# A DeepFM kernel: 384 single-row fetches divided anew between SyncE and ScalarE

### What is the reference?

```python
# x_num (512, 13), x_cat (512, 26) row numbers, K = 64, HIDDEN = [1024, 512, 256]
lin = bias + x_num @ w_num + lin_cat[fid, x_cat].sum(axis=1)
vn = x_num[:, :, None] * v_num[None, :, :]
vc = v_cat[fid, x_cat]                       # 26 embedding rows for each of 512 samples
v = jnp.concatenate([vn, vc], axis=1)
sum_v = v.sum(axis=1)
interactions = 0.5 * (sum_v * sum_v - (v * v).sum(axis=1)).sum(axis=1, keepdims=True)
deep_in = jnp.concatenate([x_num, vc.reshape(vc.shape[0], -1)], axis=1)
h = jax.nn.relu(deep_in @ W1 + b1)           # 1677 -> 1024
h = jax.nn.relu(h @ W2 + b2)                 # -> 512
h = jax.nn.relu(h @ W3 + b3)                 # -> 256
return lin + interactions + h @ Wo + bo
```

### Which lines change?

SyncE takes 312 rows: nine blocks of 32 and one of 24. ScalarE takes the other 72, loads 24 places at a time (three loads), and issues the rows in groups: 4, 4, 4 in the last part of tile 1; 3, 3, 3, 3 and 4, 4, 4 in tile 2; 3, 3, 3, 3 and 12, 12 in tile 3. In tile 3 the second group of 12 stands just ahead of the two `x_high` of the last chunks.

```diff
--- before.py
+++ after.py
@@ -50,8 +50,8 @@
 LATE = [(2, 2 * LATE_CHUNK + 1), (3, 2 * LATE_CHUNK + 1), (3, 2 * LATE_CHUNK)]
 LATE_TILES = [2, 3]
 
-SP_ROWS = 2 * P + STACK
-ACT_BURST = 4
+SP_ROWS = 2 * P + 56
+ACT_LOAD = 24
 
 ACT_CHUNKS = CHUNKS + 4
 LATE_FIELDS = [2 * LATE_CHUNK, 2 * LATE_CHUNK + 1]
@@ -273,7 +273,7 @@
             sp.dma_start(raw[:, 3, :], weights[3]).then_inc(raw_in[3], 16)
             sp.wait_ge(late_ready, 1)
             for n0 in range(0, SP_ROWS, STACK):
-                for k, number in enumerate(late_numbers(sp, n0, STACK)):
+                for k, number in enumerate(late_numbers(sp, n0, min(STACK, SP_ROWS - n0))):
                     late_row(sp, n0 + k, number)
 
             by_rows = out.rearrange("(t b) o -> t (b o)", b=P)
@@ -404,12 +404,14 @@
                 if c == 8:
                     numeric_squares()
 
-            late = iter(range(SP_ROWS, len(LATE) * P, ACT_BURST))
-
-            def rows_by_act():
-                n0 = next(late)
-                for k, number in enumerate(late_numbers(act, n0, ACT_BURST)):
-                    late_row(act, n0 + k, number)
+            def numbers_by_act(k):
+                n0 = SP_ROWS + k * ACT_LOAD
+                return iter(enumerate(late_numbers(act, n0, ACT_LOAD), n0))
+
+            def rows_by_act(numbers, count):
+                for _ in range(count):
+                    n, number = next(numbers)
+                    late_row(act, n, number)
 
             hidden1_relu(0)
             x_high(1, 0)
@@ -428,27 +430,39 @@
             hidden2_relu(0)
             squares(1, 3)
             hidden2_high(0)
+            numbers = numbers_by_act(0)
             for j in range(4, GROUPS):
-                rows_by_act()
+                rows_by_act(numbers, 4)
                 squares(1, j)
-                rows_by_act()
 
             for t in range(2, TILES):
                 hidden1_relu(t - 1)
                 hidden1_high(t - 1, 0)
                 hidden1_high(t - 1, 1)
-                rows_by_act()
+                rows_by_act(numbers, 3)
                 squares(t, 0)
                 hidden2_relu(t - 1)
                 hidden2_high(t - 1)
-                for j in range(1, GROUPS - 2):
-                    rows_by_act()
-                    squares(t, j)
-                    rows_by_act()
-                for c in (CHUNKS - 2, CHUNKS - 1):
-                    if t == LAST:
-                        x_high(t, c)
-                    squares(t, c // 2)
+                rows_by_act(numbers, 3)
+                squares(t, 1)
+                rows_by_act(numbers, 3)
+                squares(t, 2)
+                rows_by_act(numbers, 3)
+                numbers = numbers_by_act(t - 1)
+                squares(t, 3)
+                rows_by_act(numbers, 4 if t < LAST else 12)
+                squares(t, 4)
+                if t < LAST:
+                    rows_by_act(numbers, 4)
+                    squares(t, 5)
+                    rows_by_act(numbers, 4)
+                    squares(t, 6)
+                else:
+                    rows_by_act(numbers, 12)
+                    x_high(t, 11)
+                    squares(t, 5)
+                    x_high(t, 12)
+                    squares(t, 6)
 
 
             act.wait_ge(l1_half0, TILES)
```

### What does the profiler show before the change?

How to read it: one execution, slowest core, us unless ns; L and a number is a source line. 1 busy time by engine, 2 the same in 40 slices (tenths; PEclk the granted TensorE clock), 3 DMA queues, 4 the chain that set the end, 5 groups by cost and what they waited for, 6 DMA issues and landing times.

```text
span 161.3 us, 2860 instructions
## 1 busy us (share of the span) xinstructions
PE 136.7 (85%) x647; PEld 106.3 (66%) x647; DVE 87.1 (54%) x254; ACT 53.8 (33%) x129; POOL 97.0 (60%) x108
## 2 busy tenths in 40 slices
PE   0249968989999999999399999985999999169994
PEld 0137646757766787876288888764788877056992
DVE  3545785997787950746262366454422765021732
ACT  3425537976797302210320211116102111113320
POOL 3777777777777777777777777777777720000000
PEclk9999999999999999999999999998699999968999
DMA  3968799798864332432433423323433310000000
GB/s 92 364 127 192 215 262 310 197 268 247 255 181 89 27 29 29 31 29 28 28 32 28 28 31 28 33 24 31 28 30 30 26 19 1 1 0 0 4 0 2
DMA packets 7403, 13.60 MB, mean 84 GB/s; under 512 B 3285, under 2 KB 3418, under 8 KB 7386
## 3 DMA queue, kind: packets, MB, share of 16 engines
q0 software_dynamic: 3232, 3.37, 22.9%
q10 hardware_dynamic: 2448, 7.82, 15.5%
q1 hardware_dynamic: 1706, 2.23, 4.4%
HBM read 13.41 MB, written 0.00 MB: 83 GB/s over the span
## 4 chain that ended last, share of the span: by engine, by line
PE 44%; ACTq 22%; DMA 10%; issue 8%; ACT 7%; POOL 4%; DVE 4%
ACTq L257 18%; PE acc L782 5%; PE acc L785 5%; PE acc L775 4%; DMA raw<-in_weights 4%; POOL g L309 4%; DMA g<-in_table,rows 4%; ACT junk_sq L352 4%; PE acc L844 4%; PE acc L845 4%; ACTq L247 4%; PE acc L848 3%; PE xt_ps L753 2%; PE ht_ps L835 2%; DVE w_lo L510 2%
## 5 line engine op out<-in xcount | busy, mean ns | idle before, releaser
L309 POOL DMA_INDIRECT g<-in_table,rows x101 | 96.1, 952 | 32.4 <-issue 26.8
L782 PE MATMUL acc<-w_lo,x_hi 128*128 128x512 f32 x90 | 33.4, 453 | 0.0
L775 PE MATMUL acc<-w_hi,x_hi 128*128 128x512 f32 x90 | 30.1, 417 | 0.0
L785 PE MATMUL acc<-w_hi,x_lo 128*128 128x512 f32 x90 | 29.2, 407 | 0.0
L540 DVE CAST x_hi<-xt_ps 128x128 fp32r<-128x128 f32 x33 | 9.5, 289 | 28.6 <-PE xt_ps L753 28.6
L352 ACT ACTIVATE junk_sq<-g 128x256 bf16<-128x256 f32 (+1 forms) x28 | 11.1, 396 | 41.4 <-issue 41.3
L542 DVE TENSOR_TENSOR x_lo<-xt_ps,x_hi 128x128 fp32r<-128x128 f32 x52 | 15.1, 290 | 16.7 <-ACT x_hi L342 15.4
L753 PE MATMUL xt_ps<-ident,g 128*128 128x128 f32 x52 | 15.0, 288 | 10.0 <-DMA g<-in_late_table 5.0
L330 ACT ACTIVATE w_hi<-raw 128x1024 fp32r<-128x1024 f32 x18 | 19.1, 1059 | 11.1 <-DMA raw<-in_weights 9.8
L785 PEld LDWEIGHTS acc<-w_hi,x_lo 128*128 128x128 f32 x90 | 17.5, 196 | 4.6 <-DVE x_lo L542 0.4
L775 PEld LDWEIGHTS acc<-w_hi,x_hi 128*128 128x128 f32 x90 | 17.1, 197 | 4.5 <-ACT x_hi L342 1.0
(11 more groups left out here) (131 smaller groups left out, 179.7 us busy)
## 6 DMA issues: line engine op xcount, KB each, us to landing
raw<-in_weights ACTq DMA_DIRECT2D x14, 512.0 KB, 5.3
g<-in_late_table SPq DMA_DIRECT2D x288, 0.3 KB
raw<-in_weights SPq DMA_DIRECT2D x4, 512.0 KB, 6.7
g<-in_table,rows POOLq DMA_INDIRECT x101, 3.4
g<-in_late_table ACTq DMA_DIRECT2D x96, 0.3 KB
hidden<-in_numeric ACTq DMA_DIRECT2D x2, 108.1 KB, 6.9
consts<-in_row_consts ACTq DMA_DIRECT2D x1, 129.0 KB
hidden<-in_numeric ACTq DMA_DIRECT2D x1, 100.1 KB, 5.6
```

The lines of the kernel that those rows point to most:

```text
L309: pool.indirect_dma_start(g[:, slot_of(t, c), a * ROW:(a + 1) * ROW], None, table, bass.IndirectOffsetOnAxis(rows[:, t, 2 * c + a:2 * c + ...
L775: pe.matmul(acc[:, :], x_hi[:, n % SLOTS, :], w_hi[:, c, w], start=(c == 0), stop=False)
L782: pe.matmul(acc[:, :], x_hi[:, n % SLOTS, :], w_lo[:, c, w], start=False, stop=False)
L785: mm = pe.matmul(acc[:, :], x_lo[:, n % SLOTS, :], w_hi[:, c, w], start=False, stop=False)
```

### What were the times without the change?

| What | us |
|---|---|
| Time, median of 3 runs | 164.54 (162.29 to 165.34) |
| The profiled execution's own time | 163.07 |
| Its span | 161.3 |
| TensorE (PE) busy | 136.7 |
| VectorE (DVE) busy | 87.1 |
| ScalarE (ACT) busy | 53.8 |
| GpSimd (POOL) busy | 97.0 |
| GpSimd's last indirect fetch starts at | 129.21 |
| its fetches land after (median, from the issue) | 3.4 |
| ScalarE, tile 3: a square with its gaps (126.48 to 127.10) | 0.62 |
| from one row fetch of a group to the next (127.66 to 127.99) | 0.33 |
| share of line 257 (row fetches) of ScalarE's queue in the chain | 18% |

### What was predicted before the run?

The prediction took ScalarE's instruction stream as the bound: turning the last row at 136.2 instead of 142.58 saves 6.4 us, plus up to 1 us of clock, so 164.5 becomes about 157.5; predicted 157.4 us, range 154.6 to 160.2.

### Did it help?

Faster: a run takes 5.9% less time than it did.

The changed kernel takes 153.06 us (median of 10 runs, 152.21 to 154.57), the kernel before 164.28 us (median of 10, 161.69 to 165.41). The ratio is 0.941, with a 95% interval of 0.934 to 0.948. The profiled execution took 153.59 us.

A forecast was written before the change was run, and what follows sets the result against it.

The forecast's parts named there:

- ScalarE's instruction stream, not TensorE, sets the pace: Where the change acts: TensorE waits for ScalarE's relu (4.9 us) and late rows (5.0 us), both from ScalarE's 96 row fetches.
- Both waits for the relu, 4.9 us in all, go: Middle tile: ScalarE gains slack before both relus, so waits of 2.8 and 2.1 us vanish and later work moves 4.9 us earlier.
- SyncE's longer list ends near 129 us and is no limit: SyncE's queue: 24 more rows and a load cost about 9.6 us after 119.5, ending near 129 without limiting the kernel.
- The strongest way to the other side: SyncE's longer tail lands its last rows only at 142 us; the time is 164. Chance within 2%: 0.08.
- The last tile's stretch on ScalarE: From the layer-2 copy: 33 rows 11.6 us, one load 1.7, four squares 2.5; last row turned about 136.2 instead of 142.58.
- TensorE's wait for late rows: Last tile: TensorE would be there at about 132, ScalarE still decides, leaving a wait of some 4 us.
- TensorE's clock: Perhaps 1.4 us more if the clock doesn't fall at 111 us; up to 1 us of clock in the sum.
- the start of the last stretch, forecast at 119.7: Last tile's layer-2 copy on ScalarE: 124.64 us before, then about 119.7, or 118.3.

### Why was the prediction too small?

The main cause of the measured gain is that ScalarE loads 24 row places at a time instead of 4. With that part alone the kernel took 151.12 us against 163.75 before; with the rows moved to SyncE and the loads kept small it took 159.35 us. The prediction said 157.4 us (154.6 to 160.2) and the changed kernel takes 153.06: the direction and the path were right, the size was off by 4.3 us. The step that failed is the price of ScalarE's last stretch, where each square was charged 0.62 us and it cost 0.12. The second is the share of TensorE's clock.

- *ScalarE's instruction stream, not TensorE, sets the pace.* Right. With all of ScalarE's row fetches left out the kernel takes 150.55 us, and TensorE's only wait of note after 40 us is 0.5 us for GpSimd's rows.
- *Both waits for the relu, 4.9 us in all, go.* Right; neither is in the trace any more.
- *SyncE's longer list ends near 129 us and is no limit.* Its last fetch was issued at 129.3 us, ahead of ScalarE's last at 133.0. The strongest way to the other side, a landing of SyncE's rows only at 142 us, did not happen. Whether the longer list slows the last landings a little is open (below).
- *The last tile's stretch on ScalarE.* This term was mis-sized. From the first fetch behind the layer-2 copy to the turn of chunk 11 the prediction's terms (11.6 us of rows, 1.7 for a load, 2.5 for four squares, 1.3 to the turn) give 17.1 us. It took 14.95 (119.71 to 134.66), against 17.94 before. The rows were charged 0.47 us for the first fetch of each group, and the squares 0.62 each, both read from rows of the kernel before. But there a load of four places stood behind the square and in front of each of these fetches. It started with the square (126.5 and 126.48 us) and ran beside it for 0.48 us; the next fetch came only when the load was done, at 0.62 us, and took 0.47. With no load between them a fetch is issued 0.10 us after the square's start and takes 0.23 us, and a square costs ScalarE's queue 0.12 us. Four squares at 0.5 us less, and four first fetches at 0.33 us like all the others instead of 0.47, are 2.6 us. The load of 24 (1.76 instead of 1.66 us) and the time from the last issue to the turn (1.67 instead of 1.3) took about 0.5 of that back, which leaves the 2.15 us. TensorE's wait for late rows, forecast at some 4 us, came out at 1.5. So the prediction took the loads out of the sum and left most of their cost in it: a small load cost 0.8 us in the kernel before, not its own 0.48, and 1.04 us where the last 12 rows were loaded in pairs.
- *TensorE's clock: perhaps 1.4 us behind the wait at 108 us, half of it counted in a turn at 136.2, and up to 1 us more.* The second mis-sized term; of the 7.1 us forecast (164.5 to 157.4) it makes 1.3. Before, the granted clock was at its lower level behind two of the waits: 0.70 on average from 110 to 115 us, behind 2.1 us of waiting, and with 0.85 us a pair of matmuls behind the 5.0 us at 137.6. After, both places run at the higher level. In the tail that gives 1.6 us (18.7 against 17.1 from the turn to the end). In the first place the stretch from the layer-2 relu of tile 0 to the first fetch behind the copy of tile 2 shrank by 6.95 us (61.10 to 54.15), 2.0 more than the waits of 4.9; most of that is the clock, as the eight or so slow matmuls there, at 0.43 instead of 0.235 us, make about 1.6 us. The prediction named only this place and not the tail, though the trace before shows both.

The forecast of 7.1 us is thus 4.9 for the relu waits, 0.8 for the last stretch (17.94 to 17.1) and 1.3 of clock. Measured in the two traces it is 4.9, 3.0 (17.94 to 14.95) and 3.6 (2.0 and 1.6), 11.5 us in all, near the 11.2 us between the medians. The two profiled spans differ by only 9.5 because the changed kernel's profile lost 2.0 us ahead of the change: its layer-2 relu of tile 0 starts at 65.56 us instead of 63.54, behind a stretch at the lower clock (0.66 from 25 to 30 us). Nothing in that stretch is changed, and in a repeat of the same kernel the relu starts at 62.83 with a clock of 1.00. By this chance the start of the last stretch, forecast at 119.7, was met at 119.71: 2.0 us of unforeseen clock were saved and 2.0 lost ahead.

That the lower clock follows the wait is seen in seven traces. From the turn to the end it takes 17.1 us behind waits of 0.6, 1.5 and 1.8 us. It takes 18.5 us behind 2.4 us with 0.9 us of waiting shortly before (a repeat of the changed kernel), 18.7 behind 5.0, 19.6 behind 6.7 and 19.5 behind 7.2. The Trainium skill (TensorE: Matmul & The Clock Gate, section "HAM oscillation — how this bites in real kernels") describes the same for a kernel whose tiles start at the low clock after a wait for a DMA. The trace agrees for the long waits. It also shows that length is not all: behind 2.8 us of waiting at 76.6 us the kernel before kept the higher clock.

Open: the other part of the change, 24 rows moved to SyncE, adds nothing to the large loads and seems to take away from them. Large loads alone took 151.12 us and the changed kernel 153.73 on the same chip, 2.6 us more: its last row went out 1.6 us later and landed another 1.1 us later, and the lower clock followed the longer wait (2.4 against 0.6 us). That 12 rows stand behind a square that waits for GpSimd is not the reason, as the kernel took 152.93 with eight of them put ahead of that square. From ScalarE's last issue to the landing it was 1.2 and 1.5 us in the two runs whose SyncE was done by 120 us (the kernel before, and large loads alone). It was 1.5, 2.6 and 2.4 us in three in which SyncE fetched until about 129 and ScalarE's last row went out at 131 to 133. But it was 1.2 us again in two in which SyncE fetched as long and that row went out at 136.6 and 137.9. So a SyncE list of 312 rows is not enough by itself to delay a landing; it may do so while its own or GpSimd's last fetches are still under way. That was not isolated.

### What carries over to other kernels?

An instruction's cost in an engine's queue is what the next useful one starts later, not its own row: compare a round that holds it with one that does not. When a price is read from a stretch, look for what else stands in it: the 0.62 us of a square here was a load. Load many registers at once: 24 places cost about 2.0 us of the queue, 4 places 0.8, so 0.08 against 0.2 us a place. When a wait of some microseconds goes, add the slow matmuls behind it to what is saved.

### What did the runs show of the hardware?

- A fetch is issued while ScalarE's square runs (0.10 us after its start in the changed kernel). So is a register load: in the kernel before one starts at 126.5 us, with the square that starts at 126.48, and takes 0.48 us. The fetch behind it is issued only when the load is done (127.10). After a load the first fetch takes 0.47 us instead of 0.23.
- A load of 32 places takes 2.12 us, of 24 1.76, of 12 1.06. One of 4 takes 0.48 us beside a square or copy and 0.59 between fetches. Fewer places are not cheaper: 3 take 0.88 us (rows moved, each group of three loading its own places), and 2 take 0.77 (the last 12 rows loaded in pairs). Why was not tested. The Trainium skill (DMA: Bandwidth & Descriptors, section "Latency and other measured facts") gives a floor of about 0.6 us for such a load. The 0.48 us seen for 4 places lies below it.
- Two loads of 24 places whose registers nobody reads were added to the changed kernel. Its trace has ScalarE's three other loads and not these.
